# Moving DMA issues from SyncE to ScalarE in a fused RWKV and gated-MLP layer

### What does this kernel compute?

```python
xn = layer_norm(x, ln1_w, ln1_b);  lx = time_shift(xn)
k = (xn * mk + lx * (1 - mk)) @ w_key          # likewise v, r
out = wkv(exp(time_decay), time_first, k, v)   # recurrence over the 4096 steps
x1 = x + out * sigmoid(r) @ w_output
xn2 = layer_norm(x1, ln2_w, ln2_b);  lx2 = time_shift(xn2)
fk = (xn2 * fmk + lx2 * (1 - fmk)) @ f_w_key   # 1024 -> 4096
fr = (xn2 * fmr + lx2 * (1 - fmr)) @ f_w_recept
x2 = x1 + sigmoid(fr) * (square(relu(fk)) @ f_w_value)
y  = _layernorm(x + x2)
h  = silu(y @ w_gate.T / 127) * (y @ w_up.T / 127)
out = _layernorm(y + h @ w_down.T / 127)
```

### Which lines change?

- Projection stage: the four loads of x for a tile are issued by ScalarE, after it has evacuated the last transpose of the tile before, rather than by SyncE.
- Key stage: ScalarE issues the stores of x1, of the squared keys (each two groups later, after the relu of group n) and of the receptance, rather than SyncE.
- Value stage: SyncE asks for the squared keys of tile q + 1 at the head of step q, ahead of that step's other loads, rather than for those of tile q; the receptance is loaded before x rather than after it.

The number and size of the transfers and all arithmetic are the same.

```diff
     def a_sync(e):
         a_x_load(e, 0)
-        a_x_load(e, 1)
...
-            if i < NA - 2:
-                a_x_load(e, i + 2)
...
     def a_scalar(e):
...
             a_evac(e, 0, dc)
+        a_x_load(e, 1)
...
             if i < NA - 1:
                 a_evac(e, i + 1, 7)
+                if i < NA - 2:
+                    a_x_load(e, i + 2)
...
     def c_sync(e):
         c_y_load(e, 1)
-        c_x1_store(e, 0)
-        c_x1_store(e, 1)
...
-                c_x1_store(e, 2 * i + 2)
-                c_x1_store(e, 2 * i + 3)
...
-            c_fk_store(e, i, 0)
...
-            c_fk_store(e, i, 1)
-            c_fk_store(e, i, 2)
...
-            for g in range(3, 6):
-                c_fk_store(e, i, g)
...
-            for g in range(6, 8):
-                c_fk_store(e, i, g)
-            for q in range(2):
-                r = 256 * i + 128 * q
-                e.wait_ge(C_sg, 4 * i + 2 * q + 2)
-                e.dma_start(sfr_tm[r:r + 128, :], sfs[q]).then_inc(C_ro[q], 16)
...
     def c_sums(e, i, q):
...
         ln_sums(e, st2[i % 2], q, x1t[k % 3], n2t[q], C_st, 2 * k)
+        c_x1_store(e, k)
...
     def c_relu(e, i, g):
...
                      AF.Relu).then_inc(C_re, 1)
+        if n >= 2:
+            c_fk_store(e, (n - 2) // 8, (n - 2) % 8)
+
+    def c_fr_store(e, i, q):
+        r = 256 * i + 128 * q
+        e.wait_ge(C_sg, 4 * i + 2 * q + 2)
+        e.dma_start(sfr_tm[r:r + 128, :], sfs[q]).then_inc(C_ro[q], 16)
...
     def c_scalar(e):
...
                     e.activation(sfs[q][:, oh * 512:oh * 512 + 512], bank[4 + 2 * q + oh],
                                  AF.Sigmoid).then_inc(C_sg, 1)
+                if q == 1:
+                    c_fr_store(e, i, 0)
             if w:
                 w_recip(e, v + 3)
+            c_fr_store(e, i, 1)
+        c_fk_store(e, NC - 1, 6)
+        c_fk_store(e, NC - 1, 7)
...
     def p_sync(e):
...
         for q in range(NQ):
+            if 2 <= q + 1 < NQ:
+                p_fk_load(e, q + 1)
             s, r = q % 2, slice(128 * q, 128 * q + 128)
             if q >= 2:
-                p_fk_load(e, q)
                 e.wait_ge(P_v, 6 * (q - 1))
             e.dma_start(sq[s], x1_tm[r, :]).then_inc(P_s[s], 16)
+            e.dma_start(sfq[s], sfr_tm[r, :]).then_inc(P_r[s], 16)
             if q >= 2:
                 e.wait_ge(P_to[s], 16 * (q // 2))
                 e.wait_ge(P_ev, q - 1)
             e.dma_start(y1q[s], x_h[r, :]).then_inc(P_x[s], 16)
-            e.dma_start(sfq[s], sfr_tm[r, :]).then_inc(P_r[s], 16)
```

### What does the profiler show before the change?

One profiled execution on the slowest core, in us unless ns is written; L12 is line 12 of the kernel. 1 busy time (PEld: TensorE's weight loads), 2 busy tenths in 40 slices (PEclk: granted clock), 3 DMA queues, 4 the chain that ended last, 5 costly groups with the idle time before them and its releaser, 6 DMA issues.

```text
span 2888.7 us, 46783 instructions; the slowest of 8 cores (2856.0 to 2888.7 us)
## 1 busy us (share of the span) xinstructions
PE 2577.4 (89%) x16756; PEld 1684.2 (58%) x16896; DVE 1358.3 (47%) x1984; ACT 824.5 (29%) x1222; POOL 307.3 (11%) x760
## 2 busy tenths in 40 slices
PE   3777888468898888899999999999999999999998
PEld 1333433246666666677544344487777777777775
DVE  3466767367787787845244433422222222222222
ACT  5345454235555555554100000011101111100110
POOL 3223233101111111100000000000000000000000
PEclk8899999789999999999999999999999999999999
DMA  9844544865454555566599887671111111111110
GB/s 192 202 157 163 186 167 161 181 179 177 159 183 155 164 180 174 183 168 165 173 245 252 241 242 234 198 138 38 37 37 45 62 41 37 38 37 45 45 51 30
DMA packets 276597, 401.57 MB, mean 139 GB/s; under 512 B 51088, under 2 KB 153488, under 8 KB 276368
## 3 DMA queue, kind: packets, MB, share of 16 engines
q1 hardware_dynamic: 242064, 327.27, 35.7%
q0 software_dynamic: 25088, 46.14, 10.2%
q10 hardware_dynamic: 9216, 25.17, 2.3%
HBM read 276.87 MB, written 159.38 MB: 151 GB/s over the span
## 4 chain that ended last, share of the span: by engine, by line
PE 58%; DMA 13%; DVE 9%; issue 8%; ACT 6%; POOL 4%; SPq 1%; DVEq 0%; ACTq 0%; POOLq 0%
PE psum L1215 23%; PE psum L1229 11%; PE psum L1087 10%; PE psum L796 7%; DMA w_d<-arena 4%; DMA arena<-w_d 3%; PE psum L469 2%; DVE arena L251 2%; DMA y_tm<-arena 2%; DMA arena<-fk_d 2%; PE psum L812 1%; PE psum L832 1%; DMA arena<-x 1%; POOL arena L364 1%; DVE arena L872 1%
## 5 line engine op out<-in xcount | busy, mean ns | idle before, releaser
L1215 PE MATMUL psum<-arena 128*128 128x256 bf16 x6144 | 674.8, 273 | 4.1 <-DVE arena L1118 4.1
L1215 PEld LDWEIGHTS psum<-arena 128*128 128x128 bf16 x6144 | 601.9, 98 | 77.9 <-issue 4.5
L796 PE MATMUL psum<-arena 128*128 128x256 bf16 x4096 | 486.7, 281 | 29.7 <-DVE arena L872 29.6
L796 PEld LDWEIGHTS psum<-arena 128*128 128x128 bf16 x4096 | 412.4, 101 | 95.1 <-issue 33.5
L1087 PE MATMUL psum<-arena 128*128 128x512 bf16 x1882 | 423.0, 385 | 26.8 <-DMA arena<-fk_d 19.0
L469 PE MATMUL psum<-arena 128*128 128x512 bf16 x1501 | 357.7, 393 | 32.8 <-ACT arena L575 11.5
L1247 DVE SCALAR_TENSOR_TENSOR arena<-psum,arena 128x512 bf16<-128x512 f32 x192 | 132.9, 692 | 506.2 <-PE psum L1215 502.0
L1241 ACT ACTIVATE arena<-psum 128x512 bf16<-128x512 f32 x192 | 114.6, 597 | 841.8 <-PE psum L1215 841.8
L1087 PEld LDWEIGHTS psum<-arena 128*128 128x128 bf16 x1920 | 189.4, 99 | 260.4 <-issue 41.0
L1229 PE MATMUL psum<-arena 128*128 128x512 bf16 x1504 | 329.8, 379 | 1.7
L469 PEld LDWEIGHTS psum<-arena 128*128 128x128 bf16 x1536 | 153.8, 101 | 216.9 <-issue 59.4
(11 more groups left out here) (94 smaller groups left out, 2004.0 us busy)
## 6 DMA issues: line engine op xcount, KB each, us to landing
arena<-x SPq DMA_DIRECT2D x96, 512.0 KB, 7.4
w_d<-arena SPq DMA_DIRECT2D x192, 256.0 KB, 2.3
arena<-w_d SPq DMA_DIRECT2D x64, 768.0 KB, 6.2
fk_d<-arena SPq DMA_DIRECT2D x128, 256.0 KB, 6.3
arena<-fk_d SPq DMA_DIRECT2D x32, 1024.0 KB, 8.7
x_tm<-arena SPq DMA_DIRECT2D x32, 512.0 KB, 6.3
arena<-x_tm SPq DMA_DIRECT2D x32, 512.0 KB, 7.2
y_tm<-arena ACTq DMA_DIRECT2D x32, 512.0 KB, 6.9
```

What stands on the lines that cost most here:

```text
L796: ins = e.matmul(fkb[2 * (g % 2) + j // 2][:, :, j % 2, :], fwk_sb[g][:, kc, j * 128:j * 128 + 128], mk2[i % 2][:, kc, :], start=(kc == 0) ...
L1215: ins = e.matmul(bank[2 * (n % 2) + w][:, 256 * j:256 * j + 256], (wg_sb, wu_sb)[w][:, kc, hc * 128:hc * 128 + 128], yf[i % 2][:, kc, :], ...
```

### How fast was the old version?

| what | value |
|---|---|
| time, median of 3 runs (lowest to highest) | 2888.46 us (2886.33 to 3129.55) |
| profiled execution, its time | 2890.3 us |
| profiled execution, span of the slowest core (the others from 2856.0) | 2888.7 us |
| TensorE / VectorE / ScalarE / GpSimd busy over the span | 89% / 47% / 29% / 11% |
| 200 to 300 us (projection): TensorE busy, granted clock, DMA share | 75.71 us, 0.91, 0.49 |
| 800 to 900 us (key): the same | 85.81 us, 0.94, 0.46 |
| 1500 to 1600 us (value): the same | 94.75 us, 1.00, 0.93 |
| 2000 to 2400 us (gated MLP): the same | 399.37 of 400 us, 1.00, 0.13 |

### Faster or slower?

The kernel needs nearly the same time, 0.41% less.

The kernel after takes 2877.78 us in the median of 20 runs (lowest 2867.67), the kernel before 2891.33 us beside it (lowest 2881.10). The ratio is 0.9959 with a 95% interval of 0.9941 to 0.9976: 0.4% faster, some 12 us. Both kernels have runs above 3000 us, in which the cores of one die were given a lower clock; the ratios here leave these out.

What follows compares the result with a forecast made beforehand. The prediction saw ScalarE held by exp(-r) stores in the projection stage and TensorE by squared-key loads in the value stage. It summed 20 + 18 + 0 = 38 us, 2888 - 38 = 2850 us, range 2818 to 2888 us.

Steps and rivals of the forecast that it cites:

- The projection stage: Projection stage: loads of x on ScalarE's queue halve its 52.3 us of waits for exp(-r) stores; 20 us won net.
- The issue on ScalarE: Projection stage: ScalarE pays 1.90 us per four x loads, 13 us for seven tiles, half of it falling into waits.
- The value stage: Value stage: loading squared keys one tile ahead removes most of TensorE's 19.0 us idle for that load; 18 us won.
- The key stage: Key stage: nothing waits for SyncE's order; twelve issues per tile fit into gaps that ScalarE has; 0 us.
- the slower kernel that the prediction named as a rival: Key stage: ScalarE has no gaps, issues add 91 us to the chain, 2941 us; slower by over 2%: 0.05.

### Why was the prediction wrong in size and right in direction?

The prediction said 2850 us, 38 us less than before: 20 us from the projection stage, 18 us from the value stage, nothing from the key stage. The kernel became faster by 0.4% (ratio 0.9959, 0.9941 to 0.9976), some 12 us. That 2877.78 us lies inside the forecast's range of 2818 to 2888 us is owed to the width of the range: of the two gains one hardly came and the other came in half.

**The main cause of the measured outcome** is the value stage: SyncE asks for the squared keys of a tile before it goes to wait for the store of an older tile. That stage went from 478.1 to 468.1 us in the mean of the cores, and SyncE's time at that wait from 163 to 4 us. The kernel before with the value stage's change alone has the ratio 0.9967, and with the early load of squared keys alone 0.9946; the issues moved to ScalarE alone have 0.9994 (0.9974 to 1.0014), which is no change that can be told.

**The projection stage: the step that failed.** ScalarE cannot write the fourth exp(-r) of a tile before the store of the first has freed its staging buffer. The prediction had this store freed from the 2 MB of x in front of it by the second queue, and put half of a wait of 52.3 us down as won; with the cost of the issue, 20 us for the stage. The stage won 3.1 us, which is within the spread between executions. ScalarE's waits for these stores went from 47.2 to 41.9 us in the mean of the cores, and behind the first tile from 26.5 to 25.0 us. The two transfers no longer stand in one line but they still use the same DMA engines at the same moment, and the store lands with the loads: 8.1 us, beside 9.2 us for a load of x, where stores in the same stretch take 2.8 us in the median. With 1/32 of the bytes of x and the same issues the waits behind the first tile were 0.5 us and the stage 17 us shorter. So it is the bytes and not the queue that hold the store. The wait was on the path, as the prediction read it from the chain, but even all of it is worth at most 17 us. The Trainium skill, "DMA: Bandwidth & Descriptors", section "Issuing engines are not separate DMA queues", says: "Initiating DMAs on multiple engines concurrently will only save the time on the sequencer it takes to initiate the DMA, which is usually small relative to the DMA itself." The trace agrees, with 25.0 us of waits left of 26.5 behind the first tile.

**The issue on ScalarE** was a term of 13 us, half of it hidden, from a row of 1.90 us for four issues. That row was misread: it is the last of the four alone. SyncE in the kernel before, 405 to 420 us (start us, us, line):

```profile
410.48 3.29 SPq L297 DMA_DIRECT2D arena<-x  x4
```

On ScalarE the four took 1.81 to 2.58 us. ScalarE's time lost to issue is 8.3 us in the mean of the cores, and its waits for the r products behind the first tile fell from 17.2 to 10.6 us, so most was hidden. The misreading hardly changed the sum, and the term is not what failed.

**The value stage: the right cause, the gain too large and partly from another wait.** The prediction saw that the load stands behind the wait for a store, and taking it out from there is what gained: with the early load alone the stage took 464.0 us. The prediction then took most of TensorE's wait for the load as won, 18 us in all. That wait fell only from 19.1 to 15.5 us. Another 5.5 us came from TensorE's waits for VectorE, which the prediction had not counted, and the stage won 10.0 us. That so much as half of the 18 us came is thus in part luck. The prediction named the nearly full DMA engines and took too little off for them: with the new order and the loads of the gate and up weights, which run in this stage, cut to 1/24 of their bytes, the waits for squared keys fall to 5.6 us and the stage to 454.2 us. With the same cut the old order takes 454.5 us. The weights' bytes are what makes the order matter, and they are also what keeps the new order from its last 14 us.

**The key stage: right.** Twelve issues more on ScalarE for each tile left it at 786.6 us (786.1 before), though at the 0.33 us that one took in the median they are some 63 us of ScalarE's time. So ScalarE had gaps for them, and the slower kernel that the prediction named as a rival, with 91 us of such issues in the chain, did not come.

### What carries over to other kernels?

When a store is late because a large load is in front of it in the queue, see first whether the two would still overlap in time on another queue: here 25.0 of 26.5 us of waits stayed. Taking the load's bytes out of that moment did help (0.5 us stayed); moving the load to another time was not tried. In a list that one engine works in order, put the request that the busiest engine needs ahead of waits for older stores, and value the gain by the DMA share of that stretch: here, at 0.88 to 0.93 from 1500 to 1600 us on the slowest cores, the new order gained 10 us and no more. With the weights' bytes cut, at about 0.75, it gained nothing, since TensorE waited for little in either order.

### What did the runs show of the hardware beyond this?

The issue of a transfer can itself take long. In the kernel after, SyncE, 1495 to 1545 us (start us, us, line):

```profile
1495.88 0.52 SPq L1028 DMA_DIRECT2D arena<-fk_d  x1
1496.81 15.11 SPq L1041 DMA_DIRECT2D arena<-x_tm  x1
1511.97 0.42 SPq L1042 DMA_DIRECT2D arena<-sfr_tm  x1
...
1517.71 0.72 SPq L1041 DMA_DIRECT2D arena<-x_tm  x1
```

The same line takes 15.11 us behind the load of squared keys of 19.45 us and 0.72 us one step later. Over the whole stage (count: duration ns min/median/max) it is:

```profile
L1041 SPq DMA_DIRECT2D arena<-x_tm x32: 334/3154/15106, 1404.5 to 1839.0; - x32
```

So some 3 us are usual for the issue right behind that load. What holds it was not tried.

The cores lag by their transfers: in the kernel after their value stages lie between 459.3 and 480.2 us, and with the weights' bytes cut between 453.6 and 455.2 us. With the full bytes one core of each neighbouring pair (0 and 1, 2 and 3, 4 and 5, 6 and 7) is 8.3 to 13.6 us longer than the other, not always the lower-numbered one; with the bytes cut the two differ by 1.6 us at most. What such a pair shares was not tried.
